# A gated block on eight cores: three roundings moved between VectorE, TensorE and DMA

### What is the reference?

```python
def block_quant(v, m_bits, bk):          # m_bits = 3, blocks of bk = 32 along the last axis
    vb = v.reshape(*lead, K // bk, bk)
    amax = jnp.max(jnp.abs(vb), axis=-1, keepdims=True)
    e = jnp.floor(jnp.log2(jnp.maximum(amax, tiny)))
    scale = jnp.exp2(e - m_bits)
    return (jnp.round(vb / scale) * scale).reshape(v.shape)

def lowprec_linear(x, w, b):
    return jnp.einsum('bsk,nk->bsn', block_quant(x), block_quant(w)) + b

def ffn(x):                              # 512 -> 2048 -> 512
    return lowprec_linear(gelu(lowprec_linear(x, w_fc, b_fc)), w_proj, b_proj)

def xattn(x, ctx):                       # one ctx of 256 rows for each batch
    return einsum('etf,efh->eth', gelu_tanh(einsum('eth,efh->etf', x, ctx)), ctx)

x = x + tanh(g_xattn) * xattn(layernorm(x), ctx)          # x: (32, 256, 512)
x = x + tanh(g_ffn) * ffn(layernorm(x))
```

### Which lines change?

Four tiles of group 0's gelu output (the fourth round of `hq[0]`, called `LATE`) and the second quarter of `projT` are no longer rounded on VectorE but by three DMAs of GpSimd's queue each: one adds the magic number to the float32 values in place, one lays the negative magic number into the bf16 result, one adds the sum to it. VectorE makes the magic numbers. Batch 2 of `x2n` goes the way of batch 3: VectorE rounds it and a DMA turns it, so that `turn("xq", 4)` and its copy go. The orders of loads and of all engines' lists are changed; the first `gelu1` is cut into halves, group 0's gelu output and group 1's change places in memory, and 26 of the 84 products that only warm TensorE go. The core of the diff (TensorE's and ScalarE's new orders are left out):

```diff
-BY_DMA = 3
+BY_DMA = 2
...
-WARM = (20, 36, 8, 20)
+WARM = (20, 18, 8, 12)
+BY_ADDING = 1
...
-TURNS = [("xn", 0, 1), ("xn", 1, 1), ("xn", 2, 2), ("xn", 4, 2), ("xn", 6, 2), ("fc", 0, 2), ("xq", 0, 2),
+TURNS = [("xn", 0, 1), ("xn", 1, 1), ("xn", 2, 2), ("xn", 4, 2), ("fc", 0, 2), ("xq", 0, 2), ("xn", 6, 2),
          ("fc", 2, 2), ("xq", 2, 2), ("fc", 4, 2), ("fc", 6, 2), ("fc", 8, 2), ("fc", 10, 2), ("fc", 12, 2),
-         ("fc", 14, 2), ("xq", 4, 2)]
+         ("fc", 14, 2)]
...
+LATE = len(ROUNDS[0]) - 1
+ROUNDS_BEFORE = [0, LATE]
...
             load_cols(0)
+            load_x(3)
             load_x(2)
-            load_x(3)
+            load_rows(0)
             load_x(5)
-            load_rows(0)
             load_x(4)
-            load_x(7)
             load_cols(1)
+            load_fc_bias()
             load_fc(0)
             load_rows(1)
+            load_x(7)
             load_x(6)
             load_fc(1)
+            load_proj(0)
             load_cols(2)
             load_fc(2)
+            load_cols(3)
+            load_proj(1)
             load_rows(2)
-            load_proj(0)
-            load_proj(1)
+            load_fc(3)
             load_proj(2)
-            load_cols(3)
-            load_fc(3)
+            load_proj(3)
             load_rows(3)
-            load_proj(3)
-            load_fc_bias()
             load_fc(4)
             load_proj_bias()
+            turn_by_dma(2)
             turn_by_dma(3)
             for m in range(GT):
                 store_first(m)
...
+            def late(sign):
+                t, end, _, _ = ROUNDS[0][LATE]
+                return t, end, hmagic[:, sign].unsqueeze(1).broadcast_to([P, end - t, TOK])
+
+            def add_magic():
+                t, end, magic = late(0)
+                pool.wait_ge(hmagic_done, 1)
+                pool.wait_ge(gelu_done, HT)
+                pool.wait_ge(habs_ready, HT // 2)
+                nc.gpsimd.dma_start(hid[0][:, t:end, :], magic, accum_op=ALU.add).then_inc(magic_added, 16)
+                nc.gpsimd.tensor_scalar(hmagic[:, 1], hmagic[:, 0], -1.0, 0.0, ALU.mult, ALU.add).then_inc(hminus_done, 1)
+
+            def take_magic():
+                t, end, magic = late(1)
+                pool.wait_ge(hminus_done, 1)
+                nc.gpsimd.dma_start(hq[0][:, t:end, :], magic).then_inc(minus_laid, 16)
+                pool.wait_ge(magic_added, 16)
+                pool.wait_ge(minus_laid, 16)
+                nc.gpsimd.dma_start(hq[0][:, t:end, :], hid[0][:, t:end, :], accum_op=ALU.add).then_inc(magic_taken, 16)
+
+
+            def proj_late(sign):
+                return pmagic[:, sign].unsqueeze(1).broadcast_to([P, HT, DC])
+
+            def add_proj_magic():
+                pool.wait_ge(pmagic_done, 1)
+                pool.wait_ge(bias_in, 16)
+                nc.gpsimd.dma_start(proj_raw[BY_ADDING], proj_late(0), accum_op=ALU.add).then_inc(pmagic_added, 16)
+                nc.gpsimd.tensor_scalar(pmagic[:, 1], pmagic[:, 0], -1.0, 0.0, ALU.mult, ALU.add).then_inc(pminus_done, 1)
+                pool.wait_ge(pminus_done, 1)
+                nc.gpsimd.dma_start(projT[:, :, DC * BY_ADDING:DC * (BY_ADDING + 1)], proj_late(1)).then_inc(pminus_laid, 16)
+
+            def take_proj_magic():
+                pool.wait_ge(pmagic_added, 16)
+                pool.wait_ge(pminus_laid, 16)
+                nc.gpsimd.dma_start(projT[:, :, DC * BY_ADDING:DC * (BY_ADDING + 1)], proj_raw[BY_ADDING],
+                                    accum_op=ALU.add).then_inc(pmagic_taken, 16)
...
+            add_proj_magic()
+            norm2(3)
+            take_proj_magic()
             bias_times_gate()
             add_bias(0)
-            norm2(3)
+            add_magic()
+            take_magic()
             add_bias(1)
...
+            def wait_hidden(g, n):
+                if g == 0 and n == LATE:
+                    pe.wait_ge(magic_taken, 16)
+                else:
+                    pe.wait_ge(hq_ready, ROUNDS_BEFORE[g] + n + 1)
+
             def project(g, n):
 
                 t, _, m, end = ROUNDS[g][n]
-                pe.wait_ge(hq_ready, ROUNDS_BEFORE[g] + n + 1)
+                wait_hidden(g, n)
...
+                    pe.wait_ge(pmagic_taken, 16)
...
+            def proj_magic():
+                dve.wait_ge(pboth_done, 1)
+                nc.vector.tensor_scalar(pmagic[:, 0], pexp[:, DC * BY_ADDING:DC * (BY_ADDING + 1)], TINY, MAGIC,
+                                        ALU.max, ALU.mult).then_inc(pmagic_done, 1)
...
             def proj_rounded(half):
-                at = columns(half)
-                dve.wait_ge(pint_done, 2 * half + 2)
+                at = slice(0, DC) if half == 0 else columns(half)
+                dve.wait_ge(pint_done, 2 * half + 1)
                 nc.vector.tensor_tensor(projT[:, :, at], projT[:, :, at].bitcast(I16),
-                                        pstep[:, at].unsqueeze(1).broadcast_to([P, HT, 2 * DC]), ALU.mult).then_inc(proj_ready, 1)
+                                        pstep[:, at].unsqueeze(1).broadcast_to([P, HT, at.stop - at.start]),
+                                        ALU.mult).then_inc(proj_ready, 1)
...
+            def hidden_magic():
+                dve.wait_ge(hmask_done, 1)
+                nc.vector.tensor_scalar(hmagic[:, 0], hexp[:], TINY, MAGIC, ALU.max, ALU.mult).then_inc(hmagic_done, 1)
...
             norm1(2)
             norm1(3)
+            stats1(3)
             residual1(0)
-            stats1(3)
             residual1(1)
             stats2(0)
+            magic_fc(0)
             stats1(4)
-            magic_fc(0)
-            magic_fc(1)
             residual1(2)
+            round_x(0)
             residual1(3)
             stats2(1)
-            round_x(0)
+            magic_fc(1)
+            round_x(1)
             magic_fc(2)
-            round_x(1)
+            proj_scales(0)
+            proj_magic()
+            proj_int(0)
             residual1(4)
+            magic_fc(3)
             residual1(5)
             stats2(2)
-            proj_scales(0)
-            proj_int(0)
-            proj_int(1)
-            round_x(2)
+            proj_scales(1)
             residual1(6)
-            magic_fc(3)
             residual1(7)
             stats2(3)
-            proj_scales(1)
+            hidden_max(0, 0)
             magic_fc(4)
+            round_x(2)
+            round_x(3)
+            hidden_max(0, 1)
             proj_rounded(0)
-            hidden_max(0, 0)
+            hidden_max(0, 2)
             proj_int(2)
-            proj_int(3)
-            hidden_max(0, 1)
-            round_x(3)
-            hidden_max(0, 2)
-            proj_rounded(1)
             hidden_max(0, 3)
             hidden_scales(0)
+            hidden_magic()
+            proj_int(3)
+            proj_rounded(1)
             round_hidden(0, 0)
             round_hidden(0, 1)
             hidden_max(1, 0)
+            hidden_max(1, 1)
             round_hidden(0, 2)
-            hidden_max(1, 1)
             hidden_max(1, 2)
-            round_hidden(0, 3)
             hidden_max(1, 3)
             hidden_scales(1)
-            for n in range(0, 8):
+            for n in range(0, 10):
                 round_hidden(1, n)
-            residual2(4)
-            round_hidden(1, 8)
-            round_hidden(1, 9)
-            residual2(5)
-            residual2(6)
-            residual2(7)
+            for n in range(4, 8):
+                residual2(n)
```

More of the change, by code:

```diff
@@ L102, in gated_block @@
         fc_raw = sb("fc_raw", [P, HT, D], F32)
-        hid = [sb_over("hid0", [P, HT, TOK], F32, "ctx"), sb_over("hid1", [P, HT, TOK], F32, "fc_raw")]
+        hid = [sb_over("hid0", [P, HT, TOK], F32, "fc_raw"), sb_over("hid1", [P, HT, TOK], F32, "ctx")]
         proj_front = sb("proj_front", [P, 2, HT, DC], F32)
@@ L111, in gated_block @@
         act1 = sb("act1", [P, B, FT, S], F32)
-        habs = sb_over("habs", [P, RING, HC, TOK], BF16, "act1")
+        habs = [sb_over("habs0", [P, RING, HC, TOK], BF16, "ctx", B * D * FT * 4), sb_over("habs1", [P, RING, HC, TOK], BF16, "act1")]
         x2n = sb("x2n", [P, RING * MB, D], F32)
@@ L128, in gated_block @@
         xexp = sb("xexp", [P, RING, MB, P // DB, DB], BF16)
-        x16 = sb("x16", [P, MB * (B - BY_DMA), D], BF16)
+        x16 = sb_over("x16", [P, MB * (B - BY_DMA), D], BF16, "act1")
         xsteps = sb("xsteps", [P, 3, MB * DB], BF16)
@@ L134, in gated_block @@
         pinv = sb("pinv", [P, D], BF16)
+        pmagic = sb("pmagic", [P, 2, DC], F32)
         hmax = sb("hmax", [P, HC // 2, TOK], BF16)
@@ L138, in gated_block @@
         hinv = sb("hinv", [P, TOK], BF16)
+        hmagic = sb_over("hmagic", [P, 2, TOK], F32, "fcexp")
         ps_h = psum("ps_h", [P, 2, TOK], F32)
@@ L173, in gated_block @@
         hmask_done, spare_done = sem("hmask_done"), sem("spare_done")
+        pmagic_done, pminus_done, pmagic_added, pminus_laid, pmagic_taken = (
```

(150 more changed lines are left out.)

1 line of the change is left out of this document (removed).

### What did one profiled run look like?

How to read it: one execution, slowest core, us unless ns; L and a number is a source line. 1 busy time by engine, 2 the same in 40 slices (tenths; PEclk the granted TensorE clock), 3 DMA queues, 4 the chain that set the end, 5 groups by cost and what they waited for, 6 DMA issues and landing times.

```text
span 124.3 us, 1674 instructions; the slowest of 8 cores (122.6 to 124.3 us)
## 1 busy us (share of the span) xinstructions
PE 114.4 (92%) x595; PEld 68.1 (55%) x602; DVE 105.2 (85%) x171; ACT 81.8 (66%) x94; POOL 20.3 (16%) x44
## 2 busy tenths in 40 slices
PE   4999799999999899999996979699999999999990
PEld 4999557758746784466662626244444444444430
DVE  1714358969999999999999999899999999999972
ACT  4421127399997989999999999679999802600000
POOL 2402004701202600077040000000000000820000
PEclk9999999999999999999999999999999999999998
DMA  3799999999999999409909703820000000498034
GB/s 126 181 243 300 291 289 306 336 323 337 344 328 357 336 325 292 110 0 169 171 11 200 131 0 64 264 94 5 0 0 0 0 0 0 53 134 158 1 154 183
DMA packets 7772, 20.56 MB, mean 165 GB/s; under 512 B 1876, under 2 KB 1876, under 8 KB 6868
## 3 DMA queue, kind: packets, MB, share of 16 engines
q1 hardware_dynamic: 6128, 17.31, 44.0%
q0 software_dynamic: 1632, 3.15, 15.5%
q10 hardware_dynamic: 4, 0.00, 0.0%
HBM read 14.95 MB, written 3.15 MB: 146 GB/s over the span
## 4 chain that ended last, share of the span: by engine, by line
PE 33%; ACT 27%; DMA 23%; SPq 13%; issue 2%; DVE 1%; ACTq 0%
DMA fc_raw<-w_fc_dram 23%; PE ps_t L434 11%; ACT hid L588 7%; PE ps_h L418 6%; PE ps_h L434 6%; PE ps_o L434 6%; PE ps_t L418 6%; ACT habs L615 5%; ACT fcT L561 4%; SPq L223 4%; SPq L210 4%; ACT fcT L621 3%; SPq L213 2%; ACT habs L604 2%; ACT projT L627 2%
## 5 line engine op out<-in xcount | busy, mean ns | idle before, releaser
L418 PE MATMUL ps_h<-xqT,fcT 128*128 128x512 bf16 x92 | 22.3, 379 | 3.4 <-ACT hid L588 2.0
L930 DVE TENSOR_TENSOR hq<-hid,hinv 128x1024 int16<-128x1024 f32 (+3 forms) x14 | 19.2, 1371 | 0.1
L418 PEld LDWEIGHTS ps_h<-xqT,fcT 128*128 128x128 bf16 x96 | 9.2, 97 | 15.9 <-issue 2.7
L588 ACT ACTIVATE hid<-ps_h,fc_bias 128x512 f32<-128x512 f32 x24 | 15.6, 688 | 1.5 <-PE ps_h L418 1.5
L398 PE MATMUL ps_o<-ctx,act 128*128 128x512 f32 x32 | 15.0, 601 | 0.7 <-ACT act L572 0.7
L434 PE MATMUL ps_t<-projT,hq 128*128 128x512 bf16 x62 | 14.5, 379 | 0.1
L387 PE MATMUL ps_h<-norm,ctx 128*128 128x256 f32 x64 | 14.5, 380 | 0.0
L387 PEld LDWEIGHTS ps_h<-norm,ctx 128*128 128x128 f32 x64 | 12.0, 190 | 2.6 <-ACT norm L561 0.8
L615 ACT ACTIVATE habs<-hid 128x2048 bf16<-128x2048 bf16 x6 | 11.5, 1915 | 0.4
L938 DVE TENSOR_TENSOR hq<-hq,hstep 128x1024 bf16<-128x1024 int16 (+3 forms) x14 | 10.8, 768 | 0.5
L434 PEld LDWEIGHTS ps_t<-projT,hq 128*128 128x128 bf16 x64 | 6.3, 98 | 7.5
(11 more groups left out here) (90 smaller groups left out, 188.6 us busy)
## 6 DMA issues: line engine op xcount, KB each, us to landing
fc_raw<-w_fc_dram SPq DMA_DIRECT2D x3, 1024.0 KB, 28.2
x<-x_dram SPq DMA_DIRECT2D x8, 256.0 KB, 8.1
ctx<-cols_dram SPq DMA_DIRECT2D x4, 512.0 KB, 14.3
ctx<-rows_dram SPq DMA_DIRECT2D x4, 512.0 KB, 17.3
proj_front<-w_proj_dram SPq DMA_DIRECT2D x2, 1024.0 KB, 24.0
proj_tail<-w_proj_dram SPq DMA_DIRECT2D x2, 1024.0 KB, 28.2
x<-y_bias POOLq DMA_DIRECT2D x2, 1024.0 KB, 7.9
out_dram<-x SPq DMA_DIRECT2D x8, 256.0 KB, 2.6
```

Source lines behind the costliest of these rows:

```text
L418: mm = pe.matmul(hidden_bank(g, t), fcT[:, k, t * P:(t + 1) * P], xqT[:, k, TOK * g:TOK * (g + 1)], start=(k == 0), stop=(k == KT - 1))
L588: nc.scalar.activation(hid[g][:, t, :], hidden_bank(g, t), ACT.Gelu, bias=fc_bias[:, t:t + 1]).then_inc(gelu_done, 1)
L930: nc.vector.tensor_tensor(hq[g][:, at, tok].bitcast(I16), hid[g][:, at, tok], hinv[:, tok].unsqueeze(1).broadcast_to([P, end - t, tok.stop ...
```

### How fast was the old version?

| what | value |
|---|---|
| time, median of three runs | 126.0 us (125.8 to 126.01) |
| time of the profiled execution | 126.12 us |
| its span on the slowest core | 124.3 us |
| busy in the span: TensorE, VectorE, ScalarE, GpSimd | 114.4, 105.2, 81.8, 20.3 us |
| busy from 30 to 40 us: TensorE, VectorE, ScalarE | 10.00, 9.46, 9.29 of 10 us |
| busy from 50 to 60 us | 9.90, 9.52, 9.88 of 10 us |
| busy from 60 to 70 us | 8.93, 9.79, 9.91 of 10 us |
| busy from 70 to 80 us | 7.87, 9.49, 9.17 of 10 us |
| busy from 100 to 110 us | 9.95, 9.59, 2.75 of 10 us |
| the chain that ended last | loads until 45.6 us, ScalarE until 79.5 us, TensorE until 121.1 us |

### What was predicted before the run?

VectorE was taken to set the pace: group 0's scales at about 80.5 us, 22.3 us to group 1's, then 15.4 us of rounds and four 0.72 us residuals to 121.1 against 121.9 before; forecast 125.0 us, range 123.3 to 126.6.

### Did it help?

New time over old: 1.057, so slower.

The changed kernel took 133.42 us (median of four runs, 132.4 to 133.68) against 126.0 us before: a ratio of 1.057 with a 95% interval of 1.0517 to 1.0624. The profiled execution took 133.48 us, with a span of 131.7 us against 124.3.

The account below looks back on a forecast made before the run.

Parts of the forecast that it names:

- TensorE may start group 1 about 4 us earlier, without the copied turn of xq: TensorE at group 1's start: about 4 us earlier without the copied turn, but then waiting for VectorE's rounds.
- The magic DMAs: GpSimd's chained DMAs for the late gelu round: 7.9 us per 1 MB addition, about 20 us from 81 us with issue.
- The way to a slower kernel that was named: Accumulating DMAs taking 12 us each beside the stores: round at 106 us, 17.3 us of products, about 128 us; slower 0.22.
- VectorE sets the end: VectorE's list: scales at about 80.5 and 102.8 us, then 15.4 us of rounds and four residuals, ending at 121.1 us.
- VectorE has about 4 us less work: VectorE's list: rounds of group 0 and proj leave, magic scales and batch 2 of x2n come, about 4 us less.

### Why was the prediction wrong?

The forecast was 125.0 us, 1 us faster, within 123.3 to 126.6; the change took 133.42 us against 126.0. The main cause is TensorE's wait of 10.3 us, from 73.8 to 84.1 us, for the DMAs that turn batches 2 and 3 of x2n: the last of them took 13.1 us instead of the 2.5 us of before, since two transfers of GpSimd's queue (the third DMA of proj's rounding and the bias addition, which proj's DMAs push back by 17 us) ran on the DMA engines at the same time. With both held back until the turning was done, the turning DMAs landed in 2.3 to 4.8 us and TensorE waited for none of them. With the wait alone taken away (group 1 reading group 0's columns), cores at full clock had spans of 121.6 to 123.9 us, where the changed kernel had 122.3 to 131.9. With the same DMAs only issued earlier and TensorE's start as before, the kernel took 126.39 and 127.16 us in the two of six executions in which every core kept 0.99 of the clock.

- *"TensorE may start group 1 about 4 us earlier, without the copied turn of xq."* This is the step that failed. The copy was gone, and TensorE was ready 5.7 us earlier, but the copy's place was taken by a DMA, whose landing the forecast did not price at all. Group 1 started 4.7 us later than before. On the one core whose packets were traced, GpSimd's queue took 115.5% of the 16 DMA engines' time from 71 to 84 us (packets in flight together count twice), and the turning queue 12.9%.
- *The magic DMAs were looked at for the late gelu round only (the four tiles that DMAs round), not for what else the queue holds up.* The forecast put 20 us on the three DMAs of that round, and TensorE's need for it at 99 to 101 us. From 80.6 us to the landing at 101.5 us they took 21 us. The single terms were off (9.2, 11.7 and 5.9 us, the first two overlapping, against 7.9 each), the sum was not. In the changed kernel it cost nothing, as TensorE came later; with TensorE's wait removed it cost 1.1 us.
- *The way to a slower kernel that was named: additions of 12 us make that round late, 128 us.* It was the right resource and the wrong victim: the two bias additions did take 12.3 us in the median, but the short DMAs beside the long ones were hit, not the long ones' own consumer. The slower outcome, given a chance of 0.22, came by another path than this one.
- *VectorE sets the end: group 0's scales at about 80.5 us, group 1's at 102.8 us.* Group 0's came at 80.0 us. Group 1's came at 109.5 us, since VectorE waited 3.0 and 4.0 us for magnitudes that TensorE's pause delayed. With that wait taken away (group 1 reading group 0's columns) they came at 102.8 us, and the last residual ended at 121.0 us, where 121.1 was forecast. The arithmetic of VectorE's list held from group 0's scales on; the wait ahead of it was missing.
- *VectorE has about 4 us less work.* Its busy time fell by 2.1 us. The instructions taken away and added are those that were counted; the rest is four instructions that took 2.1 us longer in sum than others of their shape, three of them ahead of group 0's scales, which came on time even so.
- *No term for the clock.* After the pause the granted clock was 0.50, the level of 1.2 GHz, and the first eight products took 3.57 us instead of 1.90; until the clock was back at 1.00, at 90 us, this cost 2.2 us. The Trainium skill's page "TensorE: Matmul & The Clock Gate", section "What's actually happening", says that the throttled clock is the default and that activity releases it; the trace agrees, with 0.50 behind 10.3 us without a product.

The Trainium skill's page "DMA: Bandwidth & Descriptors", section "Issuing engines are not separate DMA queues", says that transfers started by the scalar, sync or GpSimd engine run on the same 16 DMA engines and interleave. The trace agrees: a 128 KB transfer from one queue took 13.1 us beside two of 512 KB and 1 MB from another, and 2.5 us in the kernel before, with none beside it.

Not shown is that the change brings a gain once the wait is gone. Where group 1 read group 0's columns, spans at full clock were 122.6 us in the mean against 123.7 of the kernel before, about the 1 us of the forecast; but that kernel leaves out the use of the turned half, and none of its executions had all cores at full clock. In the kernels that compute everything, the spans of cores at full clock with proj's DMAs issued early (122.3 to 123.5 us) and the executions with the old start added (126.39 and 127.16 us) lie around the kernel before.

### What carries over to other kernels?

When a copy on an engine is replaced by a DMA, the DMA's landing is a new term of the sum, and it is priced with what the other queues have in flight at that moment, not by its landing in a quiet stretch. The six DMAs that took over VectorE's roundings here, of 512 KB to 1 MB each, landed 5.9 to 11.7 us after their issue: list every transfer that the new ones push back, and put the short ones that an engine waits for where the long ones are done. A pause of TensorE was paid twice here, by the wait of 10.3 us and by 2.2 us of slower products after it.

### What did the runs show of the hardware that was not expected?

In the comparison of the changed kernel with the kernel before on one further chip, 28 of 32 core spans of the changed kernel (four executions) had a mean clock of 0.81 to 0.83, and none of 56 of the kernel before; in the first measurement there was none in 32 of the changed kernel either. The windows of one core of that run (columns as above) show the fall, with TensorE busy without a pause since 9.2 us:

```profile
12.00:13.00 1.00, 1.00 (x6) 0.88 (x5) 0.64 (x2) 0.01 (x1) 0.32 (x1) 1.00 1.02 362
13.00:14.00 1.00, 1.00 (x3) 0.41 (x2) 0.62 (x2) 0.37 (x1) 0.00 (x0) 0.92 1.02 313
14.00:15.00 1.00, 1.00 (x3) 0.45 (x2) 1.00 (x3) 0.00 (x0) 0.00 (x0) 0.81 1.10 296
```

0.81 is neither of the two levels, and it stayed to the end of the run but for TensorE's pause and what followed it. With proj's DMAs early it was 28 of 32 as well, on the same chip. With TensorE's start of before the change added to that, 10 of 48 core spans fell so, on another chip, where the kernel before had 6 of 56. So the new start may favour it, but the chips differ, and the cause stays open. The Trainium skill's page "TensorE: Matmul & The Clock Gate", section "Seeing it yourself", describes a limiter that takes a whole die to 13/16 of the clock under load. The level agrees with the 0.81 above; that it holds for the whole die does not agree: in the run with the bias held back, cores 6 and 7 kept 0.969 and 0.986 in an execution in which cores 4 and 5 had 0.828 and 0.831.
